# Softmax denominators of a wide attention: one reciprocal pass per pair of heads or per batch of the input

## The edit

The matrix of ones becomes a `selector` per pair, whose 64 columns are zero but for every eighth. All eight pairs of a batch add into one PSUM bank, and the sum of a head ends on a row of its own. VectorE takes the reciprocal of that bank once a batch, in four pieces at (0, 3) to (1, 0) of the next batch. At (1, 1) SyncE issues 16 DMAs, each of which spreads one row of 512 values over the 64 partitions of a head. ScalarE copies the unnormalised product of each pair to SBUF two pairs later. VectorE multiplies two pairs at each of (1, 3), (1, 4), (1, 5) and (2, 0) with the spread reciprocals; the first of these waits for all 16 DMAs. `wo` moves from (1, 5) to (2, 5), and the norms behind it move and stand closer together.

```diff
-        self.inverse = sb("inverse", [P, SEQ])
+        self.selector = sb("selector", [P, PAIRS, HD64])
+        self.inverse_rows = sb("inverse_rows", [P, SEQ])
+        self.inverse = sb("inverse", [P, PAIRS, SEQ])
+        self.products = sb("products", [P, PAIRS, SEQ])
         self.y, self.y_norm = sb("y", [P, TILES, D]), sb("y_norm", [P, TILES, D])
...
-        self.inverted, self.out_t_ready = sig("inverted", PAIRS * TILES), sig("out_t_ready", PAIRS)
-
-    NORMS = {(1, 5): "y_norm1", (2, 2): "y_scale", (2, 4): "y_norm2", (3, 0): "y_add", (3, 2): "norm", (3, 5): "xn"}
+        self.inverted, self.inverse_placed = sig("inverted", TILES), sig("inverse_placed", 2 * PAIRS * 16)
+        self.products_kept, self.out_t_ready = sig("products_kept", PAIRS), sig("out_t_ready", PAIRS)
+
+    NORMS = {(2, 5): "y_norm1", (3, 0): "y_scale", (3, 1): "y_norm2", (3, 2): "norm", (3, 3): "y_add", (3, 5): "xn"}
+    INVERT = {(0, 3): 0, (0, 4): 1, (0, 5): 2, (1, 0): 3}
+    PLACE_INVERSE = (1, 1)
+    NORMALISE = {(1, 3): (0, 1), (1, 4): (2, 3), (1, 5): (4, 5), (2, 0): (6, 7)}
...
+            def place_inverse(t):
+
+                sp.wait_ge(s.inverted.sem, s.inverted.at(t, TILES))
+                for p in range(PAIRS):
+                    for a in range(2):
+                        row = HD64 * a + p
+                        sp.dma_start(s.inverse[halves[a], p, :],
+                                     s.inverse_rows[row:row + 1, :].unsqueeze(1).to_broadcast([1, HD64, SEQ])).then_inc(
+                                         s.inverse_placed.sem, 16)
+
...
+                        if (pair, sub) == s.PLACE_INVERSE and kind != "first":
+                            place_inverse(t - 1)
+
+            one_by_one(sp, before, turn, lambda: place_inverse(BATCH - 1))
 
...
+            nc.gpsimd.memset(s.selector[:, :, :], 0.0).then_inc(s.cleared.sem, 1)
+            pool.wait_ge(s.cleared.sem, 3)
+            for p in range(PAIRS):
+                rows = s.selector[:, p, :].rearrange("q (r c) -> q r c", c=PAIRS)
+                nc.gpsimd.memset(rows[:, :, p], 1.0).then_inc(s.selected.sem, 1)
...
-            def invert(t, p, c):
-
-                first = isinstance(t, int) and t * PAIRS + p == 0
+            def invert(t, c):
+
                 if c == 0:
-                    dve.wait_ge(s.sums_done.sem, s.sums_done.at(t, p + 1))
-                    if not first:
-                        dve.wait_ge(s.out_t_ready.sem, s.out_t_ready.at(t, p))
-                nc.vector.reciprocal(s.inverse[:, c * P:(c + 1) * P], PS[:, SUMS, c * P:(c + 1) * P]).then_inc(
+                    dve.wait_ge(s.sums_done.sem, s.sums_done.at(t, PAIRS))
+                nc.vector.reciprocal(s.inverse_rows[:, c * P:(c + 1) * P], PS[:, SUMS, c * P:(c + 1) * P]).then_inc(
                     s.inverted.sem, 1)
 
-            def keep_products(t, p):
-
-                dve.wait_ge(s.inverted.sem, s.inverted.at(t, TILES * (p + 1)))
-                nc.vector.tensor_tensor(out_t[:, p, :], PS[:, OUT + p % 2, :], s.inverse[:, :], ALU.mult).then_inc(
+            def normalise(t, p):
+
+                if p == 0:
+                    dve.wait_ge(s.inverse_placed.sem, s.inverse_placed.at(t, 2 * PAIRS * 16))
+                dve.wait_ge(s.products_kept.sem, s.products_kept.at(t, p + 1))
+                nc.vector.tensor_tensor(out_t[:, p, :], s.products[:, p, :], s.inverse[:, p, :], ALU.mult).then_inc(
                     s.out_t_ready.sem, 1)
 
-            def finish_pair(pair, sub, t, kind):
-
-                back, c = {3: (1, 0), 4: (1, 1), 5: (1, 2), 0: (2, 3), 1: (2, TILES)}.get(sub, (0, 0))
-                if back and (pair >= back or kind != "first"):
-                    t_of, p = (t, pair - back) if pair >= back else (t - 1, pair - back + PAIRS)
-                    if c < TILES:
-                        invert(t_of, p, c)
-                    else:
-                        keep_products(t_of, p)
+            def finish_batch(pair, sub, t):
+
+                if (pair, sub) in s.INVERT:
+                    invert(t, s.INVERT[pair, sub])
+                for p in s.NORMALISE.get((pair, sub), ()):
+                    normalise(t, p)
 
...
-                        finish_pair(pair, sub, t, kind)
+                        if kind != "first":
+                            finish_batch(pair, sub, t - 1)
...
                 chain = Chain(dve, s.link, counted[0])
-                invert(BATCH - 1, PAIRS - 2, TILES - 1)
-                keep_products(BATCH - 1, PAIRS - 2)
                 for c in range(TILES):
-                    invert(BATCH - 1, PAIRS - 1, c)
-                keep_products(BATCH - 1, PAIRS - 1)
+                    invert(BATCH - 1, c)
+                for p in range(PAIRS):
+                    normalise(BATCH - 1, p)
                 for name in s.AFTER:
...
+            def keep_products(t, p):
+
+                act.wait_ge(s.pv_done.sem, s.pv_done.at(t, nu * (p + 1)))
+                if p == 0 and not (isinstance(t, int) and t == 0):
+                    act.wait_ge(s.out_t_ready.sem, s.out_t_ready.at(t, 0))
+                nc.scalar.activation(s.products[:, p, :], PS[:, OUT + p % 2, :], ACT.Copy).then_inc(
+                    s.products_kept.sem, 1)
+
...
+                        if sub == 1 and pair >= 2:
+                            keep_products(t, pair - 2)
+                        elif sub == 1 and kind != "first":
+                            keep_products(t - 1, pair - 2 + PAIRS)
...
+            pe.wait_ge(s.selected.sem, PAIRS)
...
                 if u == 0 and not (start and p < 2):
-                    pe.wait_ge(s.out_t_ready.sem, s.out_t_ready.at(t, p - 1))
+                    pe.wait_ge(s.products_kept.sem, s.products_kept.at(t, p - 1))
...
             def sum_rows(t, p):
 
                 pe.wait_ge(s.added.sem, s.added.at(t, 4 * (p + 1)))
-                if not (isinstance(t, int) and t == 0 and p == 0):
-                    pe.wait_ge(s.inverted.sem, s.inverted.at(t, TILES * p))
+                if p == 0 and not (isinstance(t, int) and t == 0):
+                    pe.wait_ge(s.inverted.sem, s.inverted.at(t, 0))
                 for a in range(2):
-                    last = nc.tensor.matmul(PS[HD64 * a:HD64 * (a + 1), SUMS, :], core.ones[:, 0:HD64],
-                                            s.sums[:, p % 2, a, :], start=True, stop=True)
+                    last = nc.tensor.matmul(PS[HD64 * a:HD64 * (a + 1), SUMS, :], s.selector[:, p, :],
+                                            s.sums[:, p % 2, a, :], start=p == 0, stop=p == PAIRS - 1)
                 last.then_inc(s.sums_done.sem, 1)
```

More of the change, by code:

```diff
@@ L1116, in __init__ @@
         self.sums = sb("sums", [P, 2, 2, SEQ])
-        self.inverse = sb("inverse", [P, SEQ])
+        self.selector = sb("selector", [P, PAIRS, HD64])
+        self.inverse_rows = sb("inverse_rows", [P, SEQ])
+        self.inverse = sb("inverse", [P, PAIRS, SEQ])
+        self.products = sb("products", [P, PAIRS, SEQ])
         self.y, self.y_norm = sb("y", [P, TILES, D]), sb("y_norm", [P, TILES, D])
-        self.cleared, self.ready = sig("cleared"), sig("ready")
+        self.cleared, self.ready, self.selected = sig("cleared"), sig("ready"), sig("selected", PAIRS)
         self.link = sig("link")
@@ L1152, in beside @@
             names.append(("max", (p + 1) // PAIRS, (p + 1) % PAIRS))
-        if (p, sub) == (1, 5):
+        if (p, sub) == (2, 5):
             names.append(("wo", -1, 0))
@@ L1251, in turn @@
                             step(stage, name, t + ahead, p)
-            one_by_one(sp, before, turn, lambda: None)
+                        if (pair, sub) == s.PLACE_INVERSE and kind != "first":
+                            place_inverse(t - 1)
+            one_by_one(sp, before, turn, lambda: place_inverse(BATCH - 1))
         @block.gpsimd
@@ L1480, in turn, with after @@
                             step(stage, name, t + ahead, p)
-            one_by_one(act, before, turn, lambda: None)
+                        if sub == 1 and pair >= 2:
+                            keep_products(t, pair - 2)
+                        elif sub == 1 and kind != "first":
+                            keep_products(t - 1, pair - 2 + PAIRS)
+            def after():
+                keep_products(BATCH - 1, PAIRS - 2)
+                keep_products(BATCH - 1, PAIRS - 1)
+            one_by_one(act, before, turn, after)
         @block.tensor
```

## What the kernel has to compute

```python
def _L1_attn_ref(x, Wq, Wk, Wv, Wo, gamma, beta):
    q = jnp.einsum('bsd,hde->bhse', x, Wq)
    k = jnp.einsum('bsd,hde->bhse', x, Wk)
    v = jnp.einsum('bsd,hde->bhse', x, Wv)
    scores = jnp.einsum('bhse,bhte->bhst', q, k)
    causal = jnp.tril(jnp.ones((S, S), dtype=bool))
    scores = jnp.where(causal, scores / jnp.sqrt(jnp.float32(E)), jnp.float32(-jnp.inf))
    attn = jax.nn.softmax(scores, axis=-1)
    out = jnp.einsum('bhst,bhte->bhse', attn, v)
    heads = out.transpose(0, 2, 1, 3).reshape(B, S, H * E)
    y = x + heads @ Wo
    mu = jnp.mean(y, axis=-1, keepdims=True)
    var = jnp.mean(jnp.square(y - mu), axis=-1, keepdims=True)
    return (y - mu) * jax.lax.rsqrt(var + LN_EPS) * gamma + beta
...
x = x + _layernorm(_L1_attn_ref(_layernorm(x, axis=-1), ...), axis=-1)
```

## Where the time went without the edit

| what | before |
|---|---|
| median of 3 runs | 2478.96 us |
| profiled execution, span | 2469.2 us |
| TensorE, VectorE, ScalarE, GpSimd busy, whole span | 81%, 70%, 43%, 26% |
| the same from 1100 to 1200 us, in the wide attention | 87%, 79%, 41%, 51% |
| granted TensorE clock there | 0.98 |
| share of the DMA engines there | 0.25, 64 GB/s |
| reciprocals: first and last start | 759.6 and 1615.6 us |
| reciprocals, busy time in all | 256, 241.3 us on VectorE |

### One profiled run, no edit

How to read it: one execution, slowest core, us unless ns; L and a number is a source line. 1 busy time by engine, 2 the same in 40 slices (tenths; PEclk the granted TensorE clock), 3 DMA queues, 4 the chain that set the end, 5 groups by cost and what they waited for, 6 DMA issues and landing times. The chain is left out here.

```text
span 2469.2 us, 42438 instructions
## 1 busy us (share of the span) xinstructions
PE 2012.4 (81%) x12552; PEld 1019.1 (41%) x12714; DVE 1722.5 (70%) x3996; ACT 1061.2 (43%) x1981; POOL 640.8 (26%) x1122
## 2 busy tenths in 40 slices
PE   3687888867648988888888989847998989979996
PEld 1344444435524444444444445322233333327774
DVE  4477767747636776877778776847888888844666
ACT  0454545533314433334333433303666666644342
POOL 1122222211124544544444545520000000000000
PEclk9899989978859999999999999966999999989998
DMA  2400000000012222222222212100000000000000
GB/s 51 107 11 11 10 11 10 10 1 0 0 39 65 65 53 53 63 52 61 55 58 51 60 50 65 40 0 10 12 8 10 9 9 9 9 1 5 8 8 13
DMA packets 91639, 72.01 MB, mean 29 GB/s; under 512 B 22113, under 2 KB 89313, under 8 KB 91489
## 3 DMA queue, kind: packets, MB, share of 16 engines
q1 hardware_dynamic: 91488, 70.25, 11.7%
HBM read 8.60 MB, written 2.10 MB: 4 GB/s over the span
## 5 line engine op out<-in xcount | busy, mean ns | idle before, releaser
L482 ACT ACTIVATE last_probs<-banks 128x512 f32<-128x512 f32 x512 | 282.3, 594 | 161.9 <-PE banks L638 127.4
L361 DVE TENSOR_REDUCE last_neg_max<-banks 128x2 f32<-128x1024 f32 x256 | 309.4, 1221 | 56.9 <-PE banks L548 52.8
L1477 ACT ACTIVATE wide_probs<-banks 128x512 f32<-128x512 f32 (+1 forms) x384 | 200.9, 524 | 338.3 <-PE banks L1577 334.7
L1326 DVE TENSOR_REDUCE wide_neg_max<-banks 128x1 f32<-128x128 f32 (+3 forms) x512 | 229.7, 470 | 82.0 <-PE banks L1499 70.3
L482 ACT ACTIVATE first_probs<-banks 128x512 f32<-128x512 f32 (+1 forms) x384 | 190.4, 523 | 194.1 <-PE banks L638 188.3
L361 DVE TENSOR_REDUCE first_neg_max<-banks 128x2 f32<-128x256 f32 (+3 forms) x256 | 204.2, 821 | 85.6 <-PE banks L552 84.0
L1341 DVE RECIPROCAL wide_inverse<-banks 128x128 f32<-128x128 f32 x256 | 241.3, 946 | 8.8 <-PE banks L1522 8.6
L1577 PE MATMUL banks<-wide_q,wide_k 128*128 128x512 bf16 (+2 forms) x1016 | 205.4, 305 | 9.3 <-DMA wide_q<-wide_max_t 6.8
L1511 PE MATMUL banks<-wide_probs,wide_v 128*64 128x512 f32 (+3 forms) x1024 | 183.9, 460 | 3.2 <-POOL wide_probs L1301 3.2
L638 PE MATMUL banks<-last_q_alone,last_qkt 128*128 128x512 bf16 x483 | 167.7, 389 | 23.0 <-ACT last_probs L482 8.7
L548 PE MATMUL banks<-last_qkt,last_q_alone 128*128 128x512 bf16 x490 | 156.5, 399 | 26.0 <-DVE last_neg_max L361 15.1
(11 more groups left out here) (266 smaller groups left out, 3727.9 us busy)
## 6 DMA issues: line engine op xcount, KB each, us to landing
wide_q<-wide_part_high SPq DMA_DIRECT2D x128, 128.0 KB, 2.4
wide_k<-wide_part_high SPq DMA_DIRECT2D x256, 64.0 KB, 2.0
wide_q<-wide_part_low SPq DMA_DIRECT2D x128, 64.0 KB, 2.0
wide_k<-wide_part_low SPq DMA_DIRECT2D x128, 64.0 KB, 2.0
first_q_alone<-first_qkt SPq DMA_DIRECT2D x32, 128.0 KB, 2.6
last_q_alone<-last_qkt SPq DMA_DIRECT2D x32, 128.0 KB, 2.5
first_q_alone<-first_max_t SPq DMA_DIRECT2D x128, 2.0 KB
wide_q<-wide_max_t SPq DMA_DIRECT2D x128, 2.0 KB
```

Of the source, the lines that this page charges most:

```text
L361: nc.vector.tensor_reduce(s.neg_max[:, g, c, 2 * half:2 * half + 2], PS[:, bank:bank + 2, 0:keys], AX.X, ALU.max, negate=True).then_inc(s. ...
L482: nc.scalar.activation(s.probs[:, n % KEPT * GH + j, 0:width], PS[:, ST + j % 2, 0:width], ACT.Exp, scale=scale).then_inc(s.exp_done.sem, 1)
L1326: nc.vector.tensor_reduce(s.neg_max[:, p, c, a:a + 1], PS[:, n % 2, 0:P * (c + 1)], AX.X, ALU.max, negate=True).then_inc(s.row_max.sem, 1)
L1477: nc.scalar.activation(s.probs[:, sub, 0:width], PS[:, ST + i % 2, 0:width], ACT.Exp, scale=scale).then_inc(s.exp_done.sem, 1)
```

## Timing with the edit

The kernel now needs 15.0% more time.

The changed kernel takes 2847.45 us (median of 4 runs, 2845.37 to 2852.35), the kernel before 2479.45 us (4 runs): 1.150 times as long, with a 95% interval of 1.1475 to 1.1533. That is 368 us more, or some 46 us a batch.

What follows compares the result with a forecast made beforehand. The prediction took TensorE (87% busy), in step with VectorE (79%), to set the pace in the wide attention. Its terms, -45 + 66 + 16 + 2, summed to +39 us; it forecast 2515 us, range 2465 to 2565.

Steps and rivals of the forecast that it cites:

- +39 us: Whole kernel: the prediction's sum of changes, -45 for VectorE's relief, +66 for seven stops, +16 at the end, +2 for the selector.
- the 2.4 us: Spreads in a batch: the last lands perhaps 2.4 us after the issues, like other 128 KB transfers, so near 1118.5.
- the forecast 10.1 and 12: Spreads in a batch: 16 issues at 0.63 us take 10.1 us; VectorE stops at the first normalisation for about 12 us.
- the relief: Wide attention: 28 of 32 reciprocals fewer per batch shorten TensorE's waits by 38 us in 700, about 45 over the stage.
- 66 + 16: Spreads: TensorE loses 66 us over seven batches, and the exposed chain after the last batch adds 16 us.
- the 2 us allowed for the selector: Start of the kernel: making the selector adds 2 us.
- lose only 9.5 us of a stop of 12: Middle of a batch: TensorE loses 9.5 us of VectorE's stop of about 12, in each of seven batches, 66 us.
- the 2.5 us of the forecast: VectorE's stop: with two banks for row scores, TensorE gets perhaps 2.5 us further than VectorE.
- a third of that for the low part: TensorE's 59.9 us wait, in 700, for the low part freeing q and k's bank: perhaps a third saved, 20 us.
- 16 us in the sum: After the last batch: 16 issues, landing and eight products take 18 us against about 2, so 16 us more.

## Looking back

### Why the prediction was wrong

The forecast was 2515 us, a slower kernel (its terms, +39 us on 2479, add up to 2518); it took 2847 us. The main cause of the measured outcome: the 16 DMAs that spread the reciprocals each read one row of SBUF 64 times, and then a packet of 2 KB took 0.52 us on average, against 0.14 us when 64 rows were read. Issued with nothing beside them, the 16 took 41.95 us to land; the same bytes from 64 rows took 11.83 us, from four rows 8 partitions apart 22.90 us, and from four neighbouring rows 48.18 us. VectorE stood still for 347.6 us in eight stops, and TensorE with it. With the spreads reading 64 rows instead of one, the wait fell by 240 us and the kernel's time by 241 us.

- **Direction and mechanism were right.** The prediction said that VectorE would reach the first product before the spreads land and stop there, with the row maxima queued behind. The trace shows that, at the place and in the order that it gave.
- **The step that failed: "At 0.63 us an issue they take 10.1 us, and the last lands perhaps 2.4 us later, like other transfers of 128 KB".** The runs showed 2.2 us an issue and 8.6 us to landing. The transfer from which the 2.4 us were taken moves as many bytes, but reads each byte two times at most; a spread reads one partition 64 times. When they were made to read 64 rows, 10.12 us for the 16 issues and 13.58 us for the stop came out, near the forecast 10.1 and 12. So the price held for another kind of transfer. The Trainium skill (SBUF — State Buffer, on the DMA port swizzle) states that four neighbouring partitions share one port and gives about 27.2 GB/s a port; by its map the spreads under way read rows of two ports most of the time, so an estimate from the Trainium skill is 2.1 MB / 54.4 GB/s = 39 us for 16 spreads. The measured 42 us, with the landing in it, agree. For four neighbouring rows the estimate is the same and the time was 48 us, so the port alone doesn't give that one.
- **Even at the forecast price the kernel would have left the range.** With the spreads reading 64 rows it took 2606.5 us, 41 us above the top of the range of 2465 to 2565. That is 132 us more than the kernel before took beside it (2474.3 us), where the sum had 39: 43 us more for the relief, 34 us for the norms and 18 us for the spreads (100 us instead of 66 + 16), less the 2 us allowed for the selector.
- **That TensorE would lose only 9.5 us of a stop of 12 was not borne out.** It did run 2.7 us longer than VectorE, near the 2.5 us of the forecast, but it also started again 1.8 us after VectorE, since the row maxima come only after the first products. In batch 4, pair 1 took 56.5 us with the spreads and 12.7 us without them, 43.8 us more; a stop of VectorE took 347.6 / 8 = 43.5 us on average. The stop passed to the batch whole. What the low clock behind the stop (0.50 up to 910 us) adds to that was not separated.
- **The relief of 45 us was mis-sized.** Without spreads and with `wo` and the norms at their old places the kernel took 2472.8 us, 0.9991 times the time before (0.9974 to 1.0008). TensorE waited 27 us less for VectorE, not 45: the forecast took all of the wait for the maxima and a third of that for the low part, and measured were 15.5 of 22.8 us and 11.6 of 74.6 us. 21 us came back where `wo` waits for the products. From the first to the last exponential the stage was 11.5 us shorter, and the rest of the kernel took 8 us more, about 5 of them at the end of the stage, where the reciprocals and products of a whole batch come last. In pairs 5 and 6, which have no norms, nothing changed (12.1 and 12.0 us with and without the change), although VectorE has no reciprocals there any more: those are not set by VectorE's load.
- **A term was left out: the norms.** The change packs them closer, and without the spreads VectorE has 17.2 us of work in the 19.4 us of pair 3. Moving them, `wo` and the products back made the kernel without spreads 34 us faster (2506.9 to 2472.8 us), the new waits of `wo` already deducted. No run moved the norms alone; the gain lies in pairs 3 and 4 of a batch, which hold them (32.2 to 26.1 us in batch 4).
- **The end of the stage was 16 us in the sum.** TensorE's wait for the last products went from 4.3 to 50.5 us, 46 us. With spreads that read 64 rows it was 20.4 us, 16 us more than before as forecast; so the other 30 us have the same cause as the stops.

From the changed kernel back to the one before, each run undoes one thing more: 241 us (one row read 64 times), 100 us (16 spreads and their wait even from 64 rows, 2606.5 to 2506.9 us, where the forecast had 66 + 16), 34 us (`wo` and the norms) and -2 us (what remains, within the noise of its comparison). These are differences of neighbouring times, so that they give the whole of 372 us is no proof of them; the 368 us of the result were measured against another set of runs of the kernel before.

Taking the wait away alone would not have saved the kernel. With the slow spreads issued in all batches but the last and no product waiting for them, it took 2769.7 us: SyncE issues them for 35 us in front of the maxima of the next pair, and TensorE waited 283.5 us for those.

### What to carry to other kernels

Price a DMA by what it reads and writes, partition by partition, and not by its bytes: a broadcast from one row of SBUF is another transfer than a copy of the same size. Here the same sums already lay on eight rows, and reading four of them 8 partitions apart took 22.9 us instead of 42. Before a result goes out by DMA in the middle of a pipeline, look at what stands behind it in the issuing queue as well as at who waits for it; both were full stops here. And a busy share of 79% is no promise of a gain: taking 26 us of VectorE's work out of a batch of 112 us shortened it by about 2 us, and the whole kernel by nothing clear of noise (0.9991, with an interval of 0.9974 to 1.0008).

### What the runs showed of the hardware

- Four neighbouring rows read 16 times each are no better than one row read 64 times (48.18 and 41.95 us for 16 spreads); four rows 8 apart take 22.90 us.
- A DMA issue can block the issuing engine: an issue took 0.52 to 0.69 us in ordinary transfers of that stretch. The first two of the 16 spreads took 0.52 and 0.60 us, the rest 1.5 to 4.1 us; from 64 rows all 16 took 0.50 to 0.60 us. So a slow transfer shows first as a long issue on SyncE.
- DMA engines 86 to 88% busy moved 54 to 57 GB/s, where 26% busy moved 64 GB/s before the stop: the busy share tells of packets under way, and not of bytes.
- In the packet records of the trace, at the end of the stage, packets of 2 KB took on average 0.085 us with four rows 8 apart, 0.165 us with four neighbours, 0.52 us with one row and 0.14 us with 64 rows of one half. On average 4.1, 3.6, 13.2 and 13.7 of them were under way at a time. So the neighbours differ from the rows 8 apart in the length of their packets, and rows 8 apart, with the shortest packets of all, took twice as long as 64 rows because so few were under way. The Trainium skill (DMA: Bandwidth & Descriptors, on why a DMA increments its semaphore by 16) says that the number of DMA engines follows from the slowest dimension of both sides; 4 for a source of 4 rows, which agrees.
- After TensorE had stood idle in the stop, its clock was granted at 0.50 (1.2 of 2.4 GHz) up to 910 us, though it ran again from 906; from 910 to 920 us it was 0.89 and from 920 us 1.00.
